# Zero writes spread over an attention by token group, the last group's recurrence and routing placed by hand, and shared weights split beside the attention

## The diff under test

The zero writes, before 32 of 1 MB in steps 1 to 7, become 64 of 512 KB, ordered by token group, one behind each weight third and one or two behind the step's output weights, over steps 1 to 15; a group's scatters wait for that group's zeros only. The group order of the shared units becomes 0, 1, 2, 3, so that all 18 early units are of groups 0 to 2. The last group's recurrence, routing, dispatch and table become one generator per engine, `last_group`, whose yields are placed by hand; the units step it twice each instead of six times, and nothing runs it ahead on its own. In it GpSimd takes two products of the recurrence that VectorE did. The scatters of group 2 move from the end of the attention into `last_group` on GpSimd. The high part of the shared weights is taken by ScalarE instead of VectorE, for four of six pieces beside the last attention steps; pieces 2 and 3 are fetched earlier. VectorE instead of GpSimd takes the low part of the hidden values from unit 15 on.

```diff
-ZERO_ROWS = 1024
+DVE_UNIT = 15
-SHARED = [0, 1, 3, 2]
+SHARED = [0, 1, 2, 3]
...
+        def all_zeroed(g):
+            return zeroed[g % 2], 16 * (E * (g // 2 + 1) + (3 if g % 2 == 0 else 0))
...
# TensorE
+            def last_group():
+                c, g = KT * (NG - 1), NG - 1
+                yield from pause(3)
+                last_keys(c)
+                yield from pause(5)
+                last_keys(c + 1)
+                yield from pause(5)
+                last_y(c)
+                yield from pause(5)
+                last_y(c + 1)
                 yield from pause(4)
+                turn_xt(NORM["routing", g], 0)
+                yield
+                turn_xt(NORM["routing", g], 1)
+                yield from pause(2)
+                logits(g)
+                yield
+                turn_logits(g)
+                yield from pause(3)
+                count_places(g)
+                yield from pause(2)
+                count_picks()
+                yield from pause(3)
+                turn_tables()
+                yield
...
-            side.add(wkv_group(NG - 1), routing(NG - 1), dispatch(NG - 1), make_tables())
+            side.finish()
+            side.add(last_group())
             pe.wait_ge(v_out, NSTEP)
             pe.wait_ge(a_Z, NSTEP)
             for i in range(NBEFORE + LAG):
                 if i < NBEFORE:
-                    while UNITS[i][0] == NG - 1 and NG - 1 not in done:
-                        side.step()
                     up(i)
-                side.step(3)
+                side.step()
                 if i >= LAG:
                     down(i - LAG)
-                side.step(3)
+                side.step()
             side.finish()
...
# VectorE
+            def last_group():
+                c, g = KT * (NG - 1), NG - 1
+                moments(NORM["wkv", g])
+                yield from pause(2)
+                normalised(NORM["wkv", g])
+                yield from pause(2)
+                last_peak(c)
+                last_args(c)
+                yield
+                last_more_args(c)
+                yield
+                last_den(c)
+                last_sum(c)
+                yield
+                last_num(c)
+                yield
+                last_inverse(0)
+                last_inverse(1)
+                yield
+                last_y(c)
...
# ScalarE
+            def split_weights(j):
+                act.wait_ge(sh_piece(j), 16)
+                act.wait_ge(fill_done, 12 * NHG * NG)
+                if j == 3:
+                    act.wait_ge(e_w_lo, 4)
+                if j > 3:
+                    act.wait_ge(a_output, NSTEP)
+                S.copy(up_slot[j][0], sh_raw[j][:, 0:UW]).then_inc(e_w_hi, 1)
+                S.copy(down_slot[j][0], sh_raw[j][:, UW:]).then_inc(e_w_hi, 1)
...
+                if n >= NSTEP - 1:
+                    split_weights(n - NSTEP + 1)
...
# GpSimd
             def dispatch(g):
-                yield from pause(4)
-                done.add(g)
-                yield
+                yield from pause(5)
                 for b in range(GB):
-                    scatter(g, b)
+                    if g < NG - 2:
+                        scatter(g, b)
                     yield
...
+            def last_group():
+                yield
+                scatter(NG - 2, 0)
+                yield from pause(3)
+                scatter(NG - 2, 1)
+                yield from pause(2)
+                wkv_helps(KT * (NG - 1))
+                yield from pause(2)
+                scatter(NG - 2, 2)
+                yield from pause(3)
+                scatter(NG - 2, 3)
+                yield from pause(2)
+                wkv_helps(KT * (NG - 1) + 1)
+                yield from pause(17)
+                for b in range(GB):
+                    scatter(NG - 1, b)
+                yield
...
# SyncE
             def zero(i):
-                sp.wait_ge(zero_set, 1)
-                if i < E * NT // ZERO_ROWS:
-                    to = picked_x[i * ZERO_ROWS:(i + 1) * ZERO_ROWS, :].rearrange("(p a r) d -> p a (r d)", p=P, a=4)
-                    D_(to, zero_a.unsqueeze(1).broadcast_to([P, 4, 512])).then_inc(zeroed, 16)
...
+                g, e = divmod(i, E)
+                if i == 2 * E:
+                    sp.wait_ge(*all_zeroed(0))
+                if i == 3 * E:
+                    sp.wait_ge(*all_zeroed(1))
+                at = e * NT + g * GT
+                to = picked_x[at:at + GT, :].rearrange("(p a r) d -> p a (r d)", p=P, a=2)
+                D_(to, zero_a.unsqueeze(1).broadcast_to([P, 2, 512])).then_inc(zeroed[g % 2], 16)
...
             for p in range(1, NHG * NG):
+                first, end = (q * NG * E // (NHG * NG - 1) for q in (p - 1, p))
                 for m in range(3):
                     fetch_third(3 * p + m)
+                    zero(first + m)
                 fetch_output(p)
-                for i in range(5 * (p - 1), min(5 * p, E * NT // ZERO_ROWS + 2)):
+                for i in range(first + 3, end):
                     zero(i)
```

More of the change, by code:

```diff
@@ L604, in wkv_group, with logits @@
                     yield from wkv_chunk(KT * g + kt)
[L606 to L610, removed]
+            def logits(g):
                 ts = slice(g * GT, (g + 1) * GT)
@@ L620, in routing, with count_places @@
                 m.then_inc(side_filled, 1)
-                yield from pause(11)
-            def dispatch(g):
+            def count_places(g):
                 pe.wait_ge(picked_set, g + 1)
@@ L1300, in wkv_group, with take_logits @@
                     yield from wkv_chunk(KT * g + kt)
[L1302 to L1310, removed]
+            def take_logits(g):
                 dve.wait_ge(side_filled, SIDE["turn", g] + 1)
@@ L1319, in routing, with pick @@
                                 ALU.subtract).then_inc(route_args, 1)
-                yield from pause(3)
+            def pick(g):
                 dve.wait_ge(route_exps, g + 1)
@@ L1352, in routing, with rank_picks @@
                 yield
-            def dispatch(g):
-                pairs = [P, GB, TOPK, E]
+            def routing(g):
+                moments(NORM["routing", g])
+                yield from pause(2)
+                normalised(NORM["routing", g])
+                yield from pause(5)
+                for kt in range(KT):
+                    split_xt(NORM["routing", g], kt)
+                    yield from pause(3)
+                yield from pause(2)
+                take_logits(g)
+                yield
+                lower_logits()
+                yield from pause(3)
+                yield from pick(g)
+            pairs = [P, GB, TOPK, E]
+            def rank_picks(g):
                 dve.settle()
@@ L1427, in make_tables, with last_peak, last_args @@
                 V.memset(row_at[:, NTILE:], 0).then_inc(tables_set, 1)
+            now, was = slice(1, SEG), slice(0, P)
+            def last_peak(c):
+                dve.wait_ge(side_read, SIDE["key", c] + 1)
+                V.tensor_tensor_scan(line(peak), line(decay[c % KT]), line(key), -1e38, ALU.add, ALU.max).then_inc(dve.own, dve.tick())
+            def last_args(c):
+                w = wkv_w[:, c % KT:c % KT + 1]
+                dve.settle()
+                V.scalar_tensor_tensor(out=e1b[:, :, now], in0=peak[:, :, was], scalar=w, in1=peak[:, :, now],
+                                       op0=ALU.add, op1=ALU.subtract)
+                V.tensor_tensor(e2b[:, :, now], key[:, :, now], peak[:, :, now], ALU.subtract).then_inc(wkv_args, 1)
@@ new lines, in last_more_args, with last_den @@
+            def last_more_args(c):
+                u, k = vec[:, 34 + c % KT:35 + c % KT], key[:, :, now]
+                V.scalar_tensor_tensor(out=w_q, in0=k, scalar=u, in1=peak[:, :, was], op0=ALU.add, op1=ALU.max).then_inc(dve.own, dve.tick())
+                dve.settle()
+                V.tensor_tensor(w_e1, peak[:, :, was], w_q, ALU.subtract)
+                V.scalar_tensor_tensor(out=w_e2, in0=k, scalar=u, in1=w_q, op0=ALU.add, op1=ALU.subtract).then_inc(wkv_args, 1)
+            def last_den(c):
+                dve.wait_ge(wkv_exps, 2 * c + 1)
+                V.tensor_tensor_scan(line(den), line(e1b), line(e2b), 0.0, ALU.mult, ALU.add).then_inc(dve.own, dve.tick())
@@ new lines, in last_sum, with last_num @@
+            def last_sum(c):
+                dve.wait_ge(wkv_exps, 2 * c + 2)
+                dve.settle()
+                V.tensor_tensor(w_t1, w_e1, den[:, :, was], ALU.mult).then_inc(dve.own, dve.tick())
+                dve.settle()
+                V.tensor_tensor(w_t1, w_t1, w_e2, ALU.add).then_inc(dve.own, dve.tick())
+            def last_num(c):
+                dve.wait_ge(wkv_helped, 2 * c + 1)
+                V.tensor_tensor_scan(line(num), line(e1b), line(e2v), 0.0, ALU.mult, ALU.add).then_inc(dve.own, dve.tick())
@@ new lines, in last_inverse, with last_y @@
+            def last_inverse(half):
```

(156 more changed lines are left out.)

178 lines of the change are left out of this document (101 added, 77 removed).

## What the kernel has to compute

```python
x = x + attn(layernorm(x))      # 16 heads of 128, causal
x = x + wkv(layernorm(x), ctx)  # recurrence over the 128 tokens, for each sequence and channel
x = x + ffn(layernorm(x))       # mixture of experts, below
...
def wkv_step(aa, bb, pp, k, v):               # w = -exp(time_decay), u = time_first
    q = maximum(pp, u + k);   e1, e2 = exp(pp - q), exp(u + k - q)
    y = (e1 * aa + e2 * v) / (e1 * bb + e2)
    q2 = maximum(pp + w, k);  e1b, e2b = exp(pp + w - q2), exp(k - q2)
    return e1b * aa + e2b * v, e1b * bb + e2b, q2, y

def ffn(h):                                   # 2048 tokens, 16 experts of 176, 4 picked per token
    probs = softmax(h @ router_w.T)
    top, idx = top_k(probs, 4);  top = top / sum(top)
    routed = sum(top[k] * expert[idx[k]](h) for k in range(4))
    shared = silu(h @ sh_gate) * (h @ sh_up) @ sh_down      # 704 hidden
    return routed + sigmoid(h @ sh_gate_w) * shared
```

## Baseline

| what | value |
|---|---|
| time, median of 3 runs | 1977.72 us (1971.71 to 1977.88) |
| profiled execution, own time | 1987.48 us |
| its span | 1985.7 us |
| TensorE busy | 1656.2 us (83%) |
| VectorE busy | 1233.1 us (62%) |
| ScalarE busy | 870.7 us (44%) |
| GpSimd busy | 545.3 us (27%) |
| mean granted TensorE clock | 0.916 |

### Profiler output for the unedited kernel

How to read it: one execution, slowest core, us unless ns; L and a number is a source line. 1 busy time by engine, 2 the same in 40 slices (tenths; PEclk the granted TensorE clock), 3 DMA queues, 4 the chain that set the end, 5 groups by cost and what they waited for, 6 DMA issues and landing times. The chain is left out here.

```text
span 1985.7 us, 25633 instructions
## 1 busy us (share of the span) xinstructions
PE 1656.2 (83%) x8566; PEld 1319.4 (66%) x8566; DVE 1233.1 (62%) x2690; ACT 870.7 (44%) x2514; POOL 545.3 (27%) x442
## 2 busy tenths in 40 slices
PE   6977788987988744779999668789887999999866
PEld 5866677876877633557777446667665888788644
DVE  4643367577657736425443556766665778877878
ACT  4533334443443322312223134456434666666756
POOL 2222232362253051230001455545113122311000
PEclk9988889998999876989999757989889999999989
DMA  7255442231121024223332311100101110000001
GB/s 272 103 190 181 156 168 96 87 110 48 59 91 54 22 101 117 66 67 106 104 108 88 115 33 33 32 11 1 43 1 40 28 48 27 31 1 1 1 1 43
DMA packets 81414, 143.23 MB, mean 72 GB/s; under 512 B 8452, under 2 KB 43780, under 8 KB 81156
## 3 DMA queue, kind: packets, MB, share of 16 engines
q1 hardware_dynamic: 75140, 124.81, 19.2%
q0 software_dynamic: 6144, 16.79, 2.6%
HBM read 86.90 MB, written 54.66 MB: 71 GB/s over the span
## 5 line engine op out<-in xcount | busy, mean ns | idle before, releaser
L552 PE MATMUL bank<-x_channel_major,qkv_weights_split 128*128 128x512 f32 x256 | 120.1, 469 | 48.3 <-POOL qkv_weights_split L2403 43.3
L2082 ACT ACTIVATE self_attention<-self_attention,small 128x128 f32<-128x128 f32 x256 | 100.0, 392 | 116.4 <-DVE small L1446 115.5
L703 PE MATMUL bank<-self_attention 128*128 128x256 f32 x512 | 134.6, 410 | 17.0 <-DVE residual L1465 14.0
L2586 POOL TENSOR_TENSOR cross_attention_heads<-cross_attention_heads 128x512 f32<-128x512 f32 x64 | 70.4, 1100 | 285.3 <-DVE cross_attention_heads L1798 285.2
L2298 ACT ACTIVATE cross_attention_heads<-cross_attention_heads,small 128x128 f32<-128x128 f32 x256 | 99.6, 390 | 90.3 <-DVE small L1822 90.3
L2214 ACT ACTIVATE narrow_attention<-bank,small 128x128 f32<-128x128 f32 x256 | 90.4, 365 | 108.2 <-DVE small L1688 103.5
L1048 PE MATMUL bank<-cross_attention,cross_attention_heads 128*128 128x256 f32 x512 | 124.4, 386 | 15.0 <-DVE residual L1836 10.2
L703 PEld LDWEIGHTS bank<-self_attention 128*128 128x128 f32 x512 | 104.9, 209 | 38.2 <-DVE residual L1465 17.7
L2451 POOL DMA_INDIRECT narrow_attention<-picked_outputs,dispatch x64 | 62.6, 977 | 242.0 <-DMA picked_outputs<-tiles 208.4
L2401 POOL CAST qkv_weights_split<-self_attention 128x1024 fp32r<-128x1024 f32 x45 | 48.9, 1087 | 289.6 <-DMA self_attention<-in_wqkv 252.7
L1048 PEld LDWEIGHTS bank<-cross_attention,cross_attention_heads 128*128 128x128 f32 x512 | 95.2, 190 | 38.2 <-DVE residual L1836 22.4
(11 more groups left out here) (363 smaller groups left out, 4689.7 us busy)
## 6 DMA issues: line engine op xcount, KB each, us to landing
picked_inputs<-self_attention SPq DMA_DIRECT2D x32, 1024.0 KB, 10.4
self_attention<-in_wqkv SPq DMA_DIRECT2D x48, 512.0 KB
experts_far<-picked_inputs SPq DMA_DIRECT2D x79, 128.0 KB, 2.1
picked_outputs<-tiles SPq DMA_DIRECT2D x79, 128.0 KB, 1.7
self_attention<-in_wo SPq DMA_DIRECT2D x16, 512.0 KB, 4.0
experts<-in_moe SPq DMA_DIRECT2D x4, 1408.0 KB, 12.6
self_attention<-in_bv SPq DMA_DIRECT2D x16, 256.0 KB, 4.1
bitnet_weights<-in_bitgu SPq DMA_DIRECT2D x8, 416.0 KB, 3.4
```

What stands on the lines that cost most here:

```text
L552: T.matmul(out_ap, w_hi, x_hi, start=first, stop=False)
L703: m = T.matmul(bank[7][:, 0:D], ZT_a[n % 2][:, h, :], wo_a[p % 2][:, h, :], start=h == 0, stop=h == HG - 1)
L2082: m = S.activation(P_a[u][:, h, :], P_a[u][:, h, :], ACT.Exp, bias=negmax_a[u][:, h:h + 1], accum_out=sums_a[u][:, h:h + 1])
L2586: G.tensor_tensor(x_qsq, x_queries[f % 2], x_queries[f % 2], ALU.mult).then_inc(x_squared, 1)
```

## Measured

Run time went down by 4.1%.

The changed kernel takes 1894.43 us (median of four runs, 1892.47 to 1898.10) against 1976.91 us for the kernel before (median of four): a ratio of 0.959, 95% interval 0.9568 to 0.9613. It is 82.5 us faster by the medians.

The account below looks back on a forecast made before the run. Two stretches were taken to bound the kernel: attention waits on split weights, and the stretch between attention and expert tiles. 1977.7 - 38 - 61 gave about 1879 us, range 1845 to 1925; faster 0.93, within 0.3% 0.03, slower 0.04.

Parts of the forecast that it names:

- The zeros: Attention, 60 to 330 us: spreading zero writes over fifteen steps, about 2 MB each, removes most of 43.3 us of waits; 38 us gained.
- The stretch between attention and tiles: From 700 to 880 us, TensorE busy only 102.76 of 180 us; the stretch shrinks to 119 us, 61 us gained.
- the time until the last group's slots: Between attention and tiles: slots ready after about 17 units at an estimated 5.5 us, 94 us.
- The other terms: After the slots: 16 scatters add 20 us, then some 5 us to the first tile.
- The unit's pace: Shared-expert units between attention and tiles: estimated 5.5 us each, with two late units seen following each other at 4.64 us.
- The start of the stretch: After the attention: 17.6 us wait because GpSimd issues 16 scatters before splitting shared weights; early split and deferred scatters address it.
- The thin placement: Between attention and tiles: last group's recurrence and routing threaded through 18 units instead of 12, against a 31.5 us wait.
- The late hidden splits: Shared-expert units: hidden splits moved between engines are work off the path and should cost nothing.
- The strongest way to be slower: Units wait for recurrence steps, keep 10 us each; stretch 195 us, zeros' waits only move: 1993 us; slower 0.04.

## Afterwards

### Why the prediction came out as it did

The time fell from 1976.9 to 1894.4 us, 82.5 us, inside the forecast range of 1845 to 1925 us and 15 us above the forecast of 1879. The main causes are two. Zero writes no longer stand five megabytes at a time in SyncE's queue between a wait and the attention's next weights (bunching them again behind the output weights cost 30.0 us). And between attention and expert tiles, a stretch that fell from 179.9 to 129.8 us, the last group's recurrence and routing run thinly beside all 18 shared-expert units, with weights ready at its start and GpSimd free of unit work at its end (these three, undone one by one, lengthened the stretch by 25.5, 16.7 and 8.1 us).

**The zeros: 38 us forecast, 30 to 41 measured. The size held, one step of the reasoning did not.** The forecast read 43.3 us of TensorE waiting for split weights, saw GpSimd waiting for the transfers behind that, and saw the zeros in the same in-order queue. The traces of before and after differ by 37.7 us in the attention, and with the zeros bunched again 42.8 us of that wait came back, while the attention grew by 31.0 us and the time by 30.0. But the forecast ascribed the gain to the spread, 5 MB a step against 2 MB. In the kernel before, with all 5 MB kept in the same steps and only issued ahead of the output weights instead of behind them, the time fell by 40.9 us to 1935.4 us, and TensorE was as busy between 60 and 330 us at 168 GB/s of transfers as the changed kernel at 115. What cost was the place: before SyncE issues a step's output weights it waits until the step two before is finished, and everything behind that wait is late already; five megabytes of zeros there, ahead of the next weight third, made that third's split begin 13.0 us after the third's issue instead of 4.6.

**The stretch between attention and tiles: 61 us forecast, 50.1 measured.** The mis-sized term is the time until the last group's slots, the places that its tokens are scattered to, are there: 17 units at an estimated 5.5 us, 94 us, where the trace shows 103.9 us. Both factors were off, in opposite directions, so part of the nearness is luck: fifteen units had their hidden values split when the first scatter began, and they followed each other at 6.9 us (GpSimd's splits of the first and the fifteenth begin at 668.17 and 764.72 us). The other terms held: 19.3 us from the first of 16 scatters to the last (20 forecast), and 6.6 us from there to the first tile (5). The unit's pace had been taken from two undisturbed units at 4.64 us with a guess on top. Undisturbed units did run at 4.8 to 4.9 us; it is mostly where the recurrence or the routing runs beside them that they don't, as in this piece of the changed kernel's timeline (start, duration, engine, line):

```profile
708.54 1.28 ACT L2251 ACT_TABLE_LOAD   x1
709.84 1.15 ACT L2251 ACTIVATE wkv<-wkv 128x512 f32<-128x512 f32 x2
710.89 1.13 ACT L2257 ACTIVATE wkv<-wkv 128x512 f32<-128x512 f32 x2
711.02 5.11 DVE L1519 TENSOR_TENSOR_SCAN wkv<-wkv 128x516 f32<-128x516 f32 x1 [1.07 <-ACT wkv L2251]
711.40 1.28 POOL L2746 TENSOR_TENSOR experts_split<-experts,experts_split 128x512 fp32r<-128x512 f32 x1
712.04 1.28 ACT L2373 ACT_TABLE_LOAD   x1
712.62 1.19 POOL L2648 TENSOR_TENSOR wkv<-wkv 128x512 f32<-128x512 f32 x1
713.34 0.60 ACT L2373 ACTIVATE experts<-bank 128x512 f32<-128x512 f32 x1
713.76 1.27 POOL L2649 TENSOR_TENSOR wkv<-wkv 128x512 f32<-128x512 f32 x1
...
716.05 0.66 DVE L1717 TENSOR_TENSOR experts<-experts,bank 128x512 f32<-128x512 f32 x1
...
717.26 1.06 ACT L2388 COPY experts<-bank 128x512 f32<-128x512 f32 x2
...
717.89 1.97 PE L821 MATMUL bank<-identity,experts 128*128 128x128 f32 x8 [9.70 <-ACT experts L2388]
```

TensorE idles for 24.1 of the 103.9 us, and for 9.7 us of them here. ScalarE first does the recurrence's four exponentials, with a table load of 1.28 us on either side, and reaches the unit's own activation only at 713.34 us. Then a scan of the recurrence that takes 1.22 us for the other channel half takes 5.11 us beside three GpSimd instructions, and the unit's product stands behind it on VectorE; ScalarE's copies, which TensorE's transposes need, stand behind that. The scan is the smaller part. With the 16 scatters of group 2 put back at the attention's end, GpSimd's products came later, and these were TensorE's wait ahead of the transposes (total, times, longest) and the same scan:

```profile
PE bank L821 <- ACT experts L2388: 11.3, 3, 7.7
...
720.35 1.23 DVE L1519 TENSOR_TENSOR_SCAN wkv<-wkv 128x516 f32<-128x516 f32 x1
```

The scan was short again, and 7.7 of the 9.7 us were still there. Nor does the units' pace alone set this term: in that run the first unit's split began 11.9 us later, counted from the attention's end, and the last group's first scatter only 2.4 us later. How much each link of the recurrence and the routing adds stays open, since no run changed one of them alone.

**The start of the stretch: the wait was named rightly, its remedy only in part.** The forecast saw 17.6 us lost because GpSimd issued 16 scatters before it split the shared weights, and named two remedies of the change, the split beside the attention and the deferred scatters. With the scatters alone put back the time rose by 2.5 us, within noise. With the split put behind them as well, the 17.6 us came back and the time rose by 14.1 us. While the weights are split early, the deferral buys next to nothing. What it would buy with the weights split late was not run.

**The thin placement: right, and larger than a forecast of single waits would give.** The forecast had 18 units instead of 12 share the recurrence. With six steps of it per unit, as before, instead of two, the last group's scatters could begin some 22 us earlier, but TensorE waited 25.9 us for the recurrence, twelve units' hidden splits were left after the last scatter, and the first tile came 25.5 us later. What counts is that little unit work is left when the chain ends: in the changed kernel TensorE is through with the units 10.5 us before the first tile's rows, which wait for the last scatters, arrive.

**The late hidden splits: priced at nothing, worth 11.3 us.** The forecast held that hidden splits moved between engines lie off the path. Moving units 15 to 17 from GpSimd to VectorE is what gains it: on GpSimd two of them stand behind 16 scatters, and TensorE waits 14.8 us for them.

**The strongest way to be slower** was that every unit would wait for a step of the recurrence and keep its average of 10 us. Such waits exist (13.3 us ahead of the transposes that end a group, 3.9 us for the recurrence's output), but units follow each other at 6.9 us, not 10; and no new waits on weights came up in the later steps of the attention.

Part of the gain is TensorE's clock. The same 398 matmuls of the stretch were busy for 102.22 us at a granted clock of 0.80 before, and for 94.37 us at 0.89 after. After the idle stretch of 9.7 us and eight transposes the matmuls of 512 columns start every 0.43 us (0.63 us each, the lower of the two levels, 1.2 GHz), and from the ninth on every 0.23 us.

### What to carry to other kernels

Look less at how many bytes a queue carries than at what stands in it behind a wait: filler belongs ahead of the wait, and loads that the next step needs belong directly behind it. When a serial chain and a row of independent units share in-order engines, place the chain so that little unit work is left when it ends, and take unit work off the engine that has a long run of issues to do at the end. Where two remedies are made for one wait, undo each alone and both together before crediting either; here the early split was not undone alone.

### What the hardware showed unexpectedly

VectorE and GpSimd slow each other where both read SBUF. In the kernel after, the scan of 128x516 took 1.22 us with GpSimd issuing scatters and 5.11 us beside three GpSimd instructions (a split and two products), and it ended 1.1 us after the last of those; in the kernel before the same scan took 2.29 us, beside a single one. It goes the other way too: with six steps of the last group per unit instead of two, a scan that began behind the start of a GpSimd split took 2.03 us, and GpSimd's next product, beside that scan, took 1.92 us instead of 1.19. The Trainium skill, "SBUF — State Buffer", section "SBUF: two separate sides", says that a VectorE instruction with two SBUF inputs contends with a GpSimd instruction that reads SBUF, and that whichever starts first keeps the shared ports for its whole instruction. The traces agree that the two collide (1.22, 2.29 and 5.11 us). On the second half the 5.11 us fit less well: the scan's record begins 0.4 us ahead of the first of the three, with a scatter still being issued on GpSimd, yet the scan is the one that was held, through all three. Which of them had the ports first no trace shows.
